# The last of 104 embedding blocks fetched row by row by SyncE

### What is the reference?

```
h = relu(dense_x @ bw1 + bb1)
x_bottom = relu(h @ bw2 + bb2)
sparse_embs = emb_tables[field_idx, sparse_x]          # 512 x 26 rows of 128 floats
combined = concatenate([x_bottom[:, None, :], sparse_embs], axis=1)
interactions = einsum('bfd,bgd->bfg', combined, combined)
x_int = interactions[:, rows, cols]                    # pairs f < g
t = relu(concatenate([x_bottom, x_int]) @ tw1 + tb1)
t = relu(t @ tw2 + tb2)
return sigmoid(t @ tw3 + tb3)
```

### Which lines change?

The last block (c = 103) is no longer gathered by GpSimd. Its 128 indices and table bases come in as an extra input on one partition, VectorE clips and adds them in three more operations, and SyncE loads each index into a register and issues one DMA of one table row with it, 128 times. All 128 transfers add to one semaphore, and the transpose of block 103 waits until it stands at 16 x 128.

```diff
--- before.py
+++ after.py
@@ -90,7 +90,7 @@
 WEIGHTS = TB3 + 1
 
 
-def dlrm(nc, index_base, dense_bw1, weights, pair_weights, table, out):
+def dlrm(nc, index_base, last_index_base, dense_bw1, weights, pair_weights, table, out):
     fp32, i32, u32 = mybir.dt.float32, mybir.dt.int32, mybir.dt.uint32
     ALU = mybir.AluOpType
     ACT = mybir.ActivationFunctionType
@@ -116,6 +116,11 @@
         wrap = sb("wrap", [P, GROUPS, GROUP_CHUNKS], i32)
         wrapped = sb("wrapped", [P, GROUPS, GROUP_CHUNKS], i32)
         row_index = sb("row_index", [P, GROUPS, GROUP_CHUNKS], u32)
+        last_raw = sb("last_raw", [1, 2, P], i32)
+        last_wrap = sb("last_wrap", [1, P], i32)
+        last_wrapped = sb("last_wrapped", [1, P], i32)
+        last_index = sb("last_index", [1, P], i32)
+        last_rows = sb("last_rows", [P, EMB])
         db = sb("db", [DENSE, BATCH + HID])
         w = sb("w", [P, WEIGHTS])
         wp = sb("wp", [PAIR_ROWS, PART, T1])
@@ -133,6 +138,9 @@
         gathered = [sem(f"gathered{c}") for c in range(GROUPS * GROUP_CHUNKS)]
         wrap_done, wrapped_done = sem("wrap_done"), sem("wrapped_done")
         index_ready = sem("index_ready")
+        last_index_loaded, last_gathered = sem("last_index_loaded"), sem("last_gathered")
+        last_wrap_done, last_wrapped_done = sem("last_wrap_done"), sem("last_wrapped_done")
+        last_index_ready = sem("last_index_ready")
         hidden_made, hidden_ready = sem("hidden_made"), sem("hidden_ready")
         bottom_made, bottom_ready = sem("bottom_made"), sem("bottom_ready")
         cleared = sem("cleared")
@@ -172,15 +180,22 @@
         @block.sync
         def _(sp):
             sp.dma_start(raw[:, :], index_base).then_inc(index_loaded, 16)
+            sp.dma_start(last_raw[:, :, :], last_index_base).then_inc(last_index_loaded, 16)
             sp.dma_start(w[:, :], weights).then_inc(weights_loaded, 16)
             sp.dma_start(wp[:, :, :], pair_weights).then_inc(pair_weights_loaded, 16)
+            sp.wait_ge(last_index_ready, 1)
+            for p in range(P):
+                row = sp.value_load(last_index[0:1, p:p + 1], min_val=0, max_val=SPARSE * VOCAB - 1)
+                sp.dma_start(last_rows[p:p + 1, :],
+                             table[bass.ds(row, 1), :]
+                             ).then_inc(last_gathered, 16)
             sp.wait_ge(probs_ready, ROUNDS)
             sp.dma_start(out, probs[:, :]).then_inc(stored, 16)
             sp.wait_ge(stored, 16)
 
         @block.gpsimd
         def _(pool):
-            for c in range(GROUPS * GROUP_CHUNKS):
+            for c in range(GROUPS * GROUP_CHUNKS - 1):
                 group, k = divmod(c, GROUP_CHUNKS)
                 if c < 2:
                     pool.wait_ge(index_ready, c + 1)
@@ -210,6 +225,15 @@
             dve.wait_ge(index_loaded, 16)
             make_indices(0, 1, 1)
             make_indices(1, GROUPS, 2)
+            dve.wait_ge(last_index_loaded, 16)
+            nc.vector.tensor_scalar(last_wrap[:, :], last_raw[:, 0, :], 0.0, float(VOCAB),
+                                    ALU.is_lt, ALU.mult).then_inc(last_wrap_done, 1)
+            dve.wait_ge(last_wrap_done, 1)
+            nc.vector.scalar_tensor_tensor(last_wrapped[:, :], last_raw[:, 0, :], float(VOCAB - 1),
+                                           last_wrap[:, :], ALU.min, ALU.add).then_inc(last_wrapped_done, 1)
+            dve.wait_ge(last_wrapped_done, 1)
+            nc.vector.scalar_tensor_tensor(last_index[:, :], last_wrapped[:, :], 0.0, last_raw[:, 1, :],
+                                           ALU.max, ALU.add).then_inc(last_index_ready, 1)
             nc.vector.memset(fields[:, :, SPARSE + 1:SLOT], 0.0)
             nc.vector.memset(pairs[SLOT * (SPLIT - 1):, SPARSE - PART * (SPLIT - 1):, :],
                              0.0).then_inc(cleared, 1)
@@ -320,9 +344,15 @@
                     pe.wait_ge(fields_ready, v - 1)
                 for k in range(c0, c1):
                     c = group * GROUP_CHUNKS + k
-                    pe.wait_ge(gathered[c], 16)
-                    nc.tensor.transpose(rows_T[v % 2][:, (k - c0) * P:(k - c0 + 1) * P],
-                                              rows[:, c, :], w[:, IDENT:IDENT + P]).then_inc(transposed, 1)
+                    cols = slice((k - c0) * P, (k - c0 + 1) * P)
+                    if c < GROUPS * GROUP_CHUNKS - 1:
+                        pe.wait_ge(gathered[c], 16)
+                        nc.tensor.transpose(rows_T[v % 2][:, cols], rows[:, c, :],
+                                            w[:, IDENT:IDENT + P]).then_inc(transposed, 1)
+                    else:
+                        pe.wait_ge(last_gathered, 16 * P)
+                        ins = nc.tensor.transpose(rows_T[v % 2][:, cols], last_rows[:, :], w[:, IDENT:IDENT + P])
+                        ins.then_inc(transposed, 1)
 
             def multiply(group, u):
 
@@ -444,6 +474,7 @@
     pair_weights[where >= 0] = tw1[where[where >= 0]]
     arrays = {
         "index_base": np.ascontiguousarray(np.concatenate([index, base], axis=1)),
+        "last_index_base": np.ascontiguousarray(np.stack([index[:, -1], base[:, -1]]))[None],
         "dense_bw1": np.ascontiguousarray(np.concatenate([np.asarray(r_dense_x).T, np.asarray(L0_rec_bw1)], axis=1)),
         "weights": np.ascontiguousarray(weights),
         "pair_weights": pair_weights,
```

### Where does the old version spend its time?

One profiled execution on the slowest core, in us unless ns is written; L12 is line 12 of the kernel. 1 busy time (PEld: TensorE's weight loads), 2 busy tenths in 40 slices (PEclk: granted clock), 3 DMA queues, 4 the chain that ended last, 5 costly groups with the idle time before them and its releaser, 6 DMA issues.

```text
span 154.9 us, 1457 instructions
## 1 busy us (share of the span) xinstructions
PE 107.9 (70%) x448; PEld 81.0 (52%) x448; DVE 56.7 (37%) x219; ACT 39.4 (25%) x145; POOL 98.6 (64%) x108
## 2 busy tenths in 40 slices
PE   2981777777667956777777954777778945947682
PEld 1330555555555833555557832565558733835570
DVE  2710152353416151444326160526144260762500
ACT  3320031131305050223104150314022250550402
POOL 0747777777777377777777477777777477673000
PEclk9999555555555696555555796555555895685559
DMA  5312112112221112222222112111222122211000
GB/s 133 123 34 51 51 51 51 51 51 58 65 52 52 34 42 62 52 51 51 51 55 51 34 51 51 51 51 51 57 59 53 26 58 57 51 38 47 0 0 1
DMA packets 3795, 7.76 MB, mean 50 GB/s; under 512 B 1854, under 2 KB 1854, under 8 KB 3788
## 3 DMA queue, kind: packets, MB, share of 16 engines
q0 software_dynamic: 3328, 6.82, 17.3%
q1 hardware_dynamic: 434, 0.82, 1.7%
q10 hardware_dynamic: 26, 0.04, 0.1%
HBM read 7.67 MB, written 0.00 MB: 50 GB/s over the span
## 4 chain that ended last, share of the span: by engine, by line
PE 38%; POOL 24%; DMA 24%; issue 9%; DVE 2%; ACT 1%; DVEq 0%
POOL rows L189 24%; DMA rows<-table,row_index 23%; PE products L340 17%; PE rows_T L324 7%; PE top_ps L355 7%; PE rows_T L305 2%; PE products L310 2%; DMA db<-dense_bw 1%; DVE pairs L166 1%; PE top_ps L349 1%; DVE fields L224 1%; PE top_ps L370 0%; PE top_ps L364 0%; ACT top L271 0%; ACT top L277 0%
## 5 line engine op out<-in xcount | busy, mean ns | idle before, releaser
L189 POOL DMA_INDIRECT rows<-table,row_index x104 | 98.4, 946 | 42.3 <-issue 24.7
L324 PE MATMUL rows_T<-w,rows 128*128 128x128 f32 x104 | 40.5, 414 | 37.3 <-DMA rows<-table,row_index 36.9
L340 PE MATMUL products<-fields 128*128 128x104 f32 x256 | 55.1, 388 | 1.8 <-DVE fields L224 1.8
L340 PEld LDWEIGHTS products<-fields 128*128 128x128 f32 x256 | 52.9, 304 | 3.8 <-DVE fields L224 2.6
L166 ACT COPY pairs<-products 32x56 f32<-32x56 f32 (+1 forms) x128 | 31.0, 242 | 83.3 <-PE products L340 82.0
L324 PEld LDWEIGHTS rows_T<-w,rows 128*128 128x128 f32 x104 | 19.6, 192 | 56.4 <-DMA rows<-table,row_index 51.7
L224 DVE COPY fields<-rows_T 128x494 f32<-128x494 f32 (+6 forms) x83 | 22.2, 319 | 69.5 <-PE rows_T L324 69.1
L166 DVE COPY pairs<-products 32x56 f32<-32x56 f32 (+1 forms) x128 | 30.8, 241 | 17.7 <-PE products L340 16.2
L355 PE MATMUL top_ps<-pairs,wp 128*128 128x128 f32 x56 | 11.2, 381 | 1.8 <-DVE pairs L166 1.8
L355 PEld LDWEIGHTS top_ps<-pairs,wp 128*128 128x128 f32 x56 | 11.0, 299 | 2.1 <-issue 2.1
L271 ACT ACTIVATE top<-top_ps,w 128x128 f32<-128x128 f32 x4 | 1.5, 368 | 17.5 <-PE top_ps L355 17.5
(11 more groups left out here) (14 smaller groups left out, 7.2 us busy)
## 6 DMA issues: line engine op xcount, KB each, us to landing
rows<-table,row_index POOLq DMA_INDIRECT x104, 2.5
wp<-pair_weights SPq DMA_DIRECT2D x1, 448.0 KB, 3.7
w<-weights SPq DMA_DIRECT2D x1, 291.5 KB, 3.1
raw<-index_base SPq DMA_DIRECT2D x1, 58.5 KB, 2.2
db<-dense_bw ACTq DMA_DIRECT2D x1, 39.0 KB
out<-probs SPq DMA_DIRECT2D x1, 2.0 KB
```

The costliest lines, as they stand in the source:

```text
L189: nc.gpsimd.indirect_dma_start(rows[:, c, :], None, table, bass.IndirectOffsetOnAxis(row_index[:, group, k:k + 1], 0)).then_inc(gathered[c ...
L324: nc.tensor.transpose(rows_T[v % 2][:, (k - c0) * P:(k - c0 + 1) * P], rows[:, c, :], w[:, IDENT:IDENT + P]).then_inc(transposed, 1)
L340: ins = nc.tensor.matmul(products[h][:, col:col + n], four, four[:, :, 1:1 + SPARSE], start=True, stop=True)
```

### How fast was the old version?

| | us |
|---|---|
| median of 3 runs | 155.84 |
| lowest, highest | 155.71, 155.91 |
| the profiled execution's own time | 156.67 |
| span of the profiled execution | 154.9 |
| PE busy | 107.9 |
| POOL (GpSimd) busy | 98.6 |
| DVE (VectorE) busy | 56.7 |
| ACT (ScalarE) busy | 39.4 |

### What happened to the run time?

Slower: a run takes 15.9% more time than it did.

| | before | after |
|---|---|---|
| median, us (10 runs each, the same comparison) | 156.74 | 180.9 |
| lowest, highest | 155.71, 159.71 | 180.66, 181.89 |
| ratio, 95% interval | | 1.1588, 1.1555 to 1.1622 |
| span of the profiled execution | 154.9 | 179.0 |
| its own time | 156.67 | 180.84 |

What follows compares the result with a forecast made beforehand. The prediction took SyncE's serial loop of 128 rows as the bound: start 4.9 plus 147.2 us, 2.2 for the landing, 12.1 for the tail and 0.9 to the measured time give 167 us, range 155.6 to 200.

Steps and rivals of the forecast that it cites:

- price of one row in SyncE's loop: SyncE's loop: issue, gap and register load cost at least 0.92 us a row, put at 1.15 us.
- a serial loop whose end TensorE waits for: SyncE: 128 rows fetched one after the other, the last landing after the 142.78 us at which block 103 was transposed before.
- The last gather is not what TensorE waits for, so removing it wins at most some tenths: Kernel's end: TensorE is busy until 142.33 us, so taking the last gather off GpSimd wins at most some tenths of a microsecond.
- The loop starts at 4.9 us: Start of SyncE's loop: row_index is done at 4.20 us, and three more small VectorE operations take it to about 4.9.
- For the last row to be in time, a row may take 1.06 us: SyncE's loop: harmless if the 128th row lands by 142.78 us, from (142.78 - 4.9 - 2.2) / 128 = 1.06 us a row.
- The issue: SyncE's issue of one row's DMA, put at 0.42 us from an earlier SyncE issue.
- the register load: SyncE's load of one index from SBUF, placed between a 0.20 us one-element operation and a 2.2 us full transfer.
- the sequencer's gap: Gap in each row of SyncE's loop, put at 0.30 us from the gap between two gathers.
- The last row lands at 154.3 us: End of SyncE's loop: last row issued at 4.9 + 147.2 = 152.1 us, landing 2.2 us later at 154.3.
- The tail is unchanged, 12.1 us: After block 103 lands: 154.9 - 142.78 = 12.1 us to the end of the span, as before.
- Contention with the gathers, up to 1.4 us were the loop quick enough: DMA engines shared with 128 more transfers: 0.1 us on each of some 14 gather landings would be 1.4 us.
- The estimate by that figure: SyncE's row by the Trainium skill's tensor_load floor of about 600 ns: 0.42 + 0.6 = 1.02 us, no delay.

### Why the prediction had the direction right and the size wrong

The main cause of the measured 24 us (180.9 against 156.7) is the length of SyncE's loop: 128 turns of 1.258 us, one after the other, from 5.0 to 166.1 us, while block 103 is wanted at 143.8. TensorE stood for 23.3 us at its transpose. The part of the turn that tipped it is the check of the index against its bounds, 0.28 us a row: with the bounds left out and all else kept the kernel took 156.39 us. With the loads taken out as well and 128 one-row transfers kept it took 156.34; with 112 rows in the loop in place of 128 it took 160.9, 1.25 us less for each row.

The step of the prediction that failed is its price of one row in SyncE's loop: 1.15 us, against 1.258 measured. Its path (a serial loop whose end TensorE waits for) was right; that its sum came out on the right side of the limit was in part luck, as the term by term account shows:

- **The last gather is not what TensorE waits for, so removing it wins at most some tenths.** Right. With the block fetched early in one transfer, and no loop, the ratio to the kernel before was 0.9993 (0.9924 to 1.0062).
- **The loop starts at 4.9 us.** Right: the first load starts at 5.0.
- **For the last row to be in time, a row may take 1.06 us.** Right, within 0.02. With the landing as measured, 1.2 us from the start of the last issue, it is (143.8 - 1.2 - 5.0) / 128 = 1.075. Without the bounds a row takes 0.98, under it, and no loss shows; with them 1.258, over it, and TensorE waits 23.3 us.
- **A row costs 1.15 us.** Wrong, and this term decided the size: it is 1.258. The sum had an issue, a gap and a register load. The issue had been put at 0.42 and took 0.265; the register load had in effect been put at 0.43 and took 0.484; the sequencer's gap had been put at 0.30, and the gaps of a turn are about 0.27 in all. What the sum did not hold is the price of `min_val` and `max_val`: register operations of 152 ns and an assert of 18 ns, with their gaps 0.28 us a row (1.258 - 0.98, shown by leaving the bounds out). Nor did it hold the address, which took two small operations more, 37 and 29 ns. The issue, taken from a 291 KB transfer, was too dear by 0.16 us and made up for part of what was missing. That was luck: the three terms of the sum, at their measured sizes, are 0.265 + 0.484 + 0.27 = 1.02 us, under the 1.06 allowed, so without that error the same sum would have forecast no delay at all.
- **Why a miss of 9% in the row doubled the loss.** The loss is 128 x (row - 1.07), a difference of near numbers: 0.08 at 1.15, 0.19 at 1.258. The forecast loss was 11 us, the measured one 24.
- **The last row lands at 154.3 us.** It landed at 167.0: the loop ended 14.0 us later than forecast, and from the end of the last issue the landing took 0.9 us where 2.2 had been put, 1.3 less.
- **The tail is unchanged, 12.1 us.** Right: 11.9.
- **Contention with the gathers, up to 1.4 us were the loop quick enough.** Not seen: the gathers' landing has a median of 2.5 us before and after, and with 128 one-row transfers the kernel took 156.34 us, with one transfer 157.59, no slower; and with the transfers spread over 124 us (bounds left out) it took 156.39. Some 0.5 us could hide in the scatter.

The Trainium skill, in DMA: Bandwidth & Descriptors, section Latency and other measured facts, puts the floor of a tensor_load at about 600 ns. The loads here took 484 ns by the median and 461 at least, so the measurement decides. The estimate by that figure, 0.42 + 0.6 = 1.02 us a row and no delay, came out on the wrong side, since it held neither the bounds nor the address nor any gap. It also left out the gap of 0.30 us that the prediction's own sum has; with it that estimate is 1.32, above the 1.258 measured.

The Trainium skill, in DMA: Bandwidth & Descriptors, section Why a DMA increments its semaphore by 16 and not by 1, says that a DMA issued by SyncE has only the engines that it uses post their +1, and that the sequencer writes the rest itself. The packets here agree, with one engine for each row: 128 rows and the extra input bring SyncE's queue from 434 packets to 692, two for each of the 129 transfers, and in the trace a row is one packet of 512 bytes and one of 4. With block 103 in a single transfer of 128 rows the queue has 580 packets: 144 for it, which fits 128 rows and one small packet from each of 16 engines, and 2 for the extra input. That the semaphore jumps at once, no run here shows. These are the queue's rows on the pages of before and after:

```profile
q1 hardware_dynamic: 434, 0.82, 1.7%
```

```profile
q1 hardware_dynamic: 692, 0.89, 1.6%
```

### What carries over to other kernels?

A loop of loads, address and DMA on one engine's sequencer is a serial chain. Price it as the number of turns times all of its instructions and the gaps between them, not only the load and the issue, and set it against the moment at which its result is wanted. Where the two are near each other, the loss is a small difference times a large count, and one check in each turn can decide it, as the bounds did here. Before work is taken off an engine, look for what the consumer of the last piece is doing when it arrives.

### What was not expected of the hardware?

- The bounds of a register load are not free on SyncE: 0.17 us of instructions and 0.28 us of time in each turn (1.258 us with them, 0.98 without), 36 us over 128 rows.
- A DMA of one 512-byte row with an address from a register is issued in 0.265 us, and one with a fixed address in 0.25 by the median, against 0.43 us for the 128 x 117 input; the last of the rows landed 1.2 us after its issue began.
- Six times in the loop (19.6, 46.9, 73.6, 100.2, 127.6 and 154.2 us, some 27 us or 21 turns apart), a gap of 0.34 to 0.41 us stands where the others are under 0.07; together they are 2.1 us. They go with the loading of instructions: the instruction queue has ten packets in place of four on its profile page, and in the trace a packet of 8,192 bytes starts 1.0 to 1.4 us after the start of each of the six gaps. The run with 112 rows has five such gaps, each with its packet. Which causes which was not tried.

```profile
q14 instruction: 4, 0.03, 0.1%
```

```profile
q14 instruction: 10, 0.08, 0.1%
```

```profile
100.24 0.35 issue
```

- With the end set by SyncE, the time hardly scatters: the kernel after lay within 1.3 us in 10 runs, and executions with a mean granted TensorE clock of 0.593 and of 0.725 took 180.70 and 180.66 us, while the kernel before ranged over 4.0 us in 10 runs of the same comparison, and 3.7 us in 19 others.
